# Scores of three attention blocks by turned one-pass products, and one block's scores moved forward

## The edit

For blocks 6 to 8 the scores are computed turned: the keys are the standing operand and x moves. VectorE rounds x and the keys to float32r (x_high_T, the high half of key_halves) and subtracts for the keys' low half, GpSimd subtracts for x's (x_low_T). The two halves of the keys lie side by side in the 128 columns of one standing operand. Four float32r products of 512 columns leave in out_ps[1] the scores of both key halves, one below the other; VectorE copies them to SBUF, TensorE transposes them back into att_ps[0], VectorE adds the halves and goes on as before, now behind the sixth h of the block. Block 5's scores are computed after the second gate step of block 2 in out_ps[1], and the down steps of block 2 are put in another order around that bank. In blocks 6 and 7 the first down step stands between the fourth and the fifth gate step. The float32 weights of the path for wide weights now lie in the integer weights' space.

```diff
+SPREAD = (6, 7)
+SCORED_EARLY = 5
+TURNED_FROM = 6
...
+        x_high_T = sb("x_high_T", [P, 2, MAX_TILES * D], F32R)
+        x_low_T = sb("x_low_T", [P, MAX_TILES * D], F32R)
+        key_halves = sb("key_halves", [P, DC, B - FIRST_TURNED, 2, M], F32R)
+        scores_T = sb("scores_T", [P, BLOCK], F32)
+        scores_sum = sb("scores_sum", [P, MAX_TILES, M], F32)
...
 # GpSimd
+            def x_lows(a, j):
...
+                at = (FIRST[a] + j) * D
+                nc.gpsimd.tensor_tensor(x_low_T[:, j * D:(j + 1) * D], xT[:, at:at + D], x_high_T[:, a % 2, j * D:(j + 1) * D].bitcast(F32),
+                                        ALU.subtract).then_inc(xlow_set, 1)
...
                     h_low(k, c)
+                    if TURNED_FROM < k + 4 < NB and 1 <= c <= MAX_TILES:
+                        x_lows(k + 4, c - 1)
+                    if k + 4 == TURNED_FROM and 2 <= c < 6:
+                        x_lows(k + 4, c - 2)
...
-                if k in (1, 3):
-                    split_ctx(2 + k // 2)
+                if k in (1, 4):
+                    split_ctx(2 + k // 4)
...
 # VectorE
+                if a >= TURNED_FROM:
+                    v.tensor_reduce(scores_sum[:], bank[:].rearrange("p (j h m) -> p j m h", h=2, m=M), AX.X, ALU.add).then_inc(halves_added, 1)
...
+            def split_keys():
...
+                v.tensor_copy(high, keys).then_inc(key_highs_set, 1)
+                dve.wait_ge(key_highs_set, 1)
+                v.tensor_tensor(low, keys, high.bitcast(F32), ALU.subtract).then_inc(keys_split, 1)
+            def x_highs(a):
...
+                v.tensor_copy(x_high_T[:, a % 2], xT[:, FIRST[a] * D:FIRST[a + 1] * D]).then_inc(xhigh_set, 1)
+            def copy_scores_T(a):
+                dve.wait_ge(sT_done, a - TURNED_FROM + 1)
...
+                v.tensor_copy(scores_T[:], out_ps[1][:, 0:BLOCK]).then_inc(sT_copied, 1)
...
                 h_of(k, 0)
+                if TURNED_FROM < k + 4 < NB:
+                    x_highs(k + 4)
                 h_of(k, 1)
+                if k == 2:
+                    split_keys()
...
+                if TURNED_FROM <= k + 3 < NB:
+                    copy_scores_T(k + 3)
...
                 h_of(k, 3)
+                if k + 4 == TURNED_FROM:
+                    x_highs(k + 4)
...
-                if pairs:
+                if late and k + 3 == SCORED_EARLY:
+                    row_max(k + 3, out_ps[1])
+                elif pairs:
                     norm_stats2(k + 2, 0)
...
-                if next3 and late:
+                if SCORED_EARLY < k + 3 < TURNED_FROM:
                     row_max(k + 3)
                 h_of(k, 5)
+                if next3 and k + 3 >= TURNED_FROM:
+                    row_max(k + 3)
+                if late and k + 3 == SCORED_EARLY:
+                    norm_stats2(k + 2, 0)
+                    norm_stats2(k + 2, 1)
...
 # TensorE
+            def score_turned(a):
+                pe.wait_ge(out_free, FIRST[a - 3])
+                pe.wait_ge(keys_split, 1)
+                pe.wait_ge(xhigh_set, a - TURNED_FROM + 1)
+                pe.wait_ge(xlow_set, MAX_TILES * (a - TURNED_FROM + 1))
+                for c in range(DC):
+                    for n, half in enumerate((x_high_T[:, a % 2], x_low_T[:])):
+                        last = mm(out_ps[1][:, 0:BLOCK].rearrange("p (j t) -> p j t", t=P),
+                                  key_halves[:, c, batch_of(a, 0) - FIRST_TURNED].rearrange("p h m -> p (h m)"),
+                                  half.rearrange("p (j c t) -> p j c t", c=DC, t=P)[:, :, c],
+                                  start=(c == 0 and n == 0), stop=(c == DC - 1 and n == 1))
+                last.then_inc(sT_done, 1)
+            def turn_back(a, bank=att_ps[0]):
+                pe.wait_ge(sT_copied, a - TURNED_FROM + 1)
+                for j in range(BLOCK_TILES[a]):
+                    last = nc.tensor.transpose(bank[:, j * P:(j + 1) * P], scores_T[:, j * P:(j + 1) * P], ident[:])
+                last.then_inc(s_done, 1)
...
                 gate_up(k, 1)
-                if next2 and not late:
+                if next3 and k + 3 <= SCORED_EARLY:
                     pe.wait_ge(s_added, k + 3)
                     score(k + 3, out_ps[1])
+                if next2 and not late:
                     transpose_probs(k + 2)
+                if TURNED_FROM <= k + 3 < NB:
+                    score_turned(k + 3)
...
                 gate_up(k, 3)
+                if k in SPREAD:
+                    down(k, 0)
                 gate_up(k, 4)
-                if next3 and late:
+                if next3 and k + 3 > SCORED_EARLY:
                     pe.wait_ge(x1_ready, FIRST[k + 2] // 2 + 1)
-                    score(k + 3)
+                    if k + 3 >= TURNED_FROM:
+                        turn_back(k + 3)
+                    else:
+                        score(k + 3)
...
-                    for c in range(HC):
-                        down(k, c)
+                    if k + 3 == SCORED_EARLY:
+                        for c in range(4):
+                            down(k, c, (0, 1))
+                        pe.wait_ge(s_added, k + 4)
+                        for c in range(4):
+                            down(k, c, (2, 3))
+                        down(k, 4)
+                        down(k, 5)
+                    else:
+                        for c in range(1 if k in SPREAD else 0, HC):
+                            down(k, c)
```

More of the change, by code:

```diff
@@ L49, in gated_cross_attention_and_ffn @@
     LAST = NB - 1
+    FIRST_TURNED = FIRST[TURNED_FROM] // TPB
     with ExitStack() as stack:
@@ L138, in gated_cross_attention_and_ffn @@
         wide_flag = sb("wide_flag", [1, 1], I32)
-        wgF_T = sb("wgF_T", [P, DC, HID], F32)
-        wuF_T = sb("wuF_T", [P, DC, HID], F32)
-        wdF_T = sb("wdF_T", [P, HC, D], F32)
+        wgF_T = wg_int[:].bitcast(F32).rearrange("p (c n) -> p c n", c=DC)
+        wuF_T = wu_int[:].bitcast(F32).rearrange("p (c n) -> p c n", c=DC)
+        wdF_T = wd_int[:].bitcast(F32).rearrange("p (c n) -> p c n", c=HC)
         gen_T = sb("gen_T", [P, D], F32)
@@ L174, in gated_cross_attention_and_ffn @@
         pv_done, pv_first, x1_first = sem("pv_done"), sem("pv_first"), sem("x1_first")
+        halves_added, key_highs_set, keys_split = sem("halves_added"), sem("key_highs_set"), sem("keys_split")
+        xhigh_set, xlow_set = sem("xhigh_set"), sem("xlow_set")
+        sT_done, sT_copied = sem("sT_done"), sem("sT_copied")
         x1_ready, xn2_ready = sem("x1_ready"), sem("xn2_ready")
@@ L489, in h_low @@
                 nc.gpsimd.tensor_tensor(hlo[:, c, 0:n], h32[:, c, 0:n], hhi[:, c, 0:n], ALU.subtract).then_inc(hlo_ready, 1)
+            def x_lows(a, j):
+                if j == 0:
+                    pool.wait_ge(xhigh_set, a - TURNED_FROM + 1)
+                    if a > TURNED_FROM:
+                        pool.wait_ge(sT_done, a - TURNED_FROM)
+                at = (FIRST[a] + j) * D
+                nc.gpsimd.tensor_tensor(x_low_T[:, j * D:(j + 1) * D], xT[:, at:at + D], x_high_T[:, a % 2, j * D:(j + 1) * D].bitcast(F32),
+                                        ALU.subtract).then_inc(xlow_set, 1)
             def pool_factors(m):
@@ L613, in row_max @@
                 h, lo = soft_half(a), soft_at(a)
+                if a >= TURNED_FROM:
+                    v.tensor_reduce(scores_sum[:], bank[:].rearrange("p (j h m) -> p j m h", h=2, m=M), AX.X, ALU.add).then_inc(halves_added, 1)
+                    dve.wait_ge(halves_added, a - TURNED_FROM + 1)
                 for j in range(n):
                     b = batch_of(a, j)
-                    last = v.scalar_tensor_tensor(out=scores[:, h, lo + j], in0=bank[:, j * M:(j + 1) * M],
+                    last = v.scalar_tensor_tensor(out=scores[:, h, lo + j],
+                                                  in0=scores_sum[:, j] if a >= TURNED_FROM else bank[:, j * M:(j + 1) * M],
                                                   scalar=rsqrt[:, 0, at + j:at + j + 1], in1=b_dot[:, b * M:(b + 1) * M],
@@ L627, in row_max @@
                 v.tensor_reduce(neg_max[:, h, lo:lo + n], scores[:, h, lo:lo + n], AX.X, ALU.max, negate=True).then_inc(max_ready, 1)
+            def split_keys():
+                cols = slice(FIRST_TURNED * M, ROWS)
+                dve.wait_ge(key_copied, 2)
+                high, low = key_halves[:, :, :, 0], key_halves[:, :, :, 1]
+                keys = key_T[:, :, cols].rearrange("p c (b m) -> p c b m", m=M)
+                v.tensor_copy(high, keys).then_inc(key_highs_set, 1)
+                dve.wait_ge(key_highs_set, 1)
+                v.tensor_tensor(low, keys, high.bitcast(F32), ALU.subtract).then_inc(keys_split, 1)
+            def x_highs(a):
+                dve.wait_ge(xT_in[a], 16)
+                if a >= TURNED_FROM + 2:
+                    dve.wait_ge(sT_done, a - 1 - TURNED_FROM)
```

(18 more changed lines are left out.)

## What the kernel has to compute

```python
ex, eother = layernorm(x) @ W.T + b, ctx @ W.T + b
align = softmax(einsum('bld,bmd->blm', ex, eother))
x = x + tanh(g_xattn) * einsum('blm,bmd->bld', align, ctx)
xn = layernorm(x)
h = silu(xn @ wg.T) * (xn @ wu.T)          # 768 wide
return x + tanh(g_ffn) * (h @ wd.T)
```

## Where the time went without the edit

| | before |
|---|---|
| device time, median of 3 runs | 176.38 us (176.27 to 181.05) |
| profiled execution: device time / span | 175.98 us / 174.2 us |
| PE busy | 165.6 us (95%) |
| DVE busy | 117.9 us (68%) |
| ACT busy | 117.1 us (67%) |
| POOL busy | 93.2 us (54%) |
| granted TensorE clock, mean | 0.996 |

### Profiler output for the unedited kernel

The page is one execution under the profiler, slowest core; times in us unless marked ns, Lnnn a source line. Parts: engine busy times, 40 slices in busy tenths (PEclk is TensorE's granted clock), DMA queues, the critical chain, the costliest instruction groups (busy, mean ns, idle before and its releaser), DMA issues.

```text
span 174.2 us, 3251 instructions
## 1 busy us (share of the span) xinstructions
PE 165.6 (95%) x1089; PEld 110.7 (64%) x1089; DVE 117.9 (68%) x312; ACT 117.1 (67%) x250; POOL 93.2 (54%) x214
## 2 busy tenths in 40 slices
PE   6999899999988999999999999999999998999992
PEld 2887688787634685577656775578456743764381
DVE  1789988578967977399539955795759633754423
ACT  3587845985986666985888597868797158705530
POOL 2000558654379567555874585566655855724650
PEclk9999999999999999999999999999999999999998
DMA  5999999920030071206030504033401420322003
GB/s 166 381 329 362 410 405 415 375 76 0 0 90 0 4 122 30 120 4 120 15 135 4 104 16 152 4 61 63 151 4 27 94 120 0 71 54 120 0 4 120
DMA packets 21345, 20.59 MB, mean 118 GB/s; under 512 B 16081, under 2 KB 17361, under 8 KB 21329
## 3 DMA queue, kind: packets, MB, share of 16 engines
q1 hardware_dynamic: 21184, 20.32, 36.7%
q10 hardware_dynamic: 144, 0.07, 0.2%
HBM read 12.39 MB, written 4.19 MB: 95 GB/s over the span
## 4 chain that ended last, share of the span: by engine, by line
ACT 30%; PE 29%; DVE 26%; issue 11%; POOL 2%; DVEq 0%; ACTq 0%
PE out_ps L969 7%; DVE h L711 7%; PE gate_ps L956 7%; ACT silu L358 6%; PE up_ps L956 6%; ACT hhi L364 6%; DVE xs L667 5%; DVE y_sb L723 5%; ACT probs L312 5%; ACT xn L339 4%; ACT L312 4%; DVE scores L616 3%; ACT row_hi L348 2%; PE att_ps L1012 2%; PE out_ps L881 2%
## 5 line engine op out<-in xcount | busy, mean ns | idle before, releaser
L489 POOL TENSOR_TENSOR hlo<-h,hhi 128x512 f16<-128x512 f32 (+1 forms) x54 | 59.8, 1111 | 49.6 <-ACT hhi L364 49.5
L711 DVE SCALAR_TENSOR_TENSOR h<-up_ps,silu 128x512 f32<-128x512 f32 (+1 forms) x54 | 33.7, 625 | 28.9 <-ACT silu L358 28.7
L364 ACT CAST hhi<-h 128x512 f16<-128x512 f32 (+1 forms) x54 | 30.6, 568 | 24.8 <-DVE h L711 24.8
L358 ACT ACTIVATE silu<-gate_ps 128x512 f32<-128x512 f32 (+1 forms) x54 | 29.4, 544 | 17.7 <-PE up_ps L956 17.7
L969 PE MATMUL out_ps<-wd_T,hhi 128*128 128x256 f16 x180 | 40.3, 273 | 0.3 <-POOL hlo L489 0.3
L969 PE MATMUL out_ps<-wd_T,hlo 128*128 128x256 f16 x180 | 40.3, 273 | 0.0
L956 PE MATMUL gate_ps<-xhi,wg_T 128*128 128x512 f16 (+1 forms) x108 | 29.7, 355 | 2.6 <-DVE h L711 1.9
L956 PE MATMUL gate_ps<-xlo,wg_T 128*128 128x512 f16 (+1 forms) x108 | 29.8, 356 | 0.1
L956 PE MATMUL up_ps<-xlo,wu_T 128*128 128x512 f16 (+1 forms) x108 | 29.6, 355 | 0.0
L956 PE MATMUL up_ps<-xhi,wu_T 128*128 128x512 f16 (+1 forms) x108 | 29.5, 355 | 0.0
L969 PEld LDWEIGHTS out_ps<-wd_T,hhi 128*128 128x128 f16 x180 | 17.6, 98 | 4.0 <-POOL hlo L489 1.1
(11 more groups left out here) (145 smaller groups left out, 223.8 us busy)
## 6 DMA issues: line engine op xcount, KB each, us to landing
xs<-in_x SPq DMA_DIRECT2D x7, 512.0 KB, 10.3
xT<-in_x_T SPq DMA_DIRECT2D x7, 512.0 KB, 11.1
out_y<-y_sb SPq DMA_DIRECT2D x6, 512.0 KB, 2.6
wg_int<-in_w_gate SPq DMA_DIRECT2D x1, 768.0 KB, 16.5
wu_int<-in_w_up SPq DMA_DIRECT2D x1, 768.0 KB, 17.3
wd_int<-in_w_down SPq DMA_DIRECT2D x1, 768.0 KB, 18.1
xs<-in_x SPq DMA_DIRECT2D x2, 256.0 KB, 3.5
xT<-in_x_T SPq DMA_DIRECT2D x2, 256.0 KB, 4.0
```

The costliest lines, as they stand in the source:

```text
L358: nc.scalar.activation(silu[:, c % 2, 0:n], gate_ps[c % 2][:, 0:n], ACT.Silu, scale=1.0 / (LN_SCALE * QUANT)).then_inc(gate_free, 1)
L364: nc.scalar.copy(hhi[:, c, 0:n], h32[:, c, 0:n]).then_inc(hhi_ready, 1)
L489: nc.gpsimd.tensor_tensor(hlo[:, c, 0:n], h32[:, c, 0:n], hhi[:, c, 0:n], ALU.subtract).then_inc(hlo_ready, 1)
L711: v.scalar_tensor_tensor(out=h32[:, c, 0:n], in0=up_ps[c % 2][:, 0:n], scalar=H_SCALE / (LN_SCALE * QUANT), in1=silu[:, c % 2, 0:n], op0=A ...
```

## Expected

TensorE was taken to bound the kernel where the change acts. Terms: 1.2 us (scores) + 0.5 (down step) - 0.3 (block 2) = 1.4 us off 176.4, so 175.0 us predicted, range 173.5 to 176.6.

## On the chip

Change in run time: +2.1%.

The changed kernel took 180.39 us, median of 6 runs (179.57 to 182.69), beside 178.55 us for the kernel before in the same runs (176.14 to 182.08); some executions of either kernel run several us longer than the rest, and the ratio, taken without them, is 1.0214 with an interval from 1.0173 to 1.0254, some 3.8 us more. So the changed kernel is slower; whether by more than 2% is not settled.

A forecast was written before the change was run, and what follows sets the result against it.

The forecast's parts named there:

- TensorE bounds the kernel, so the time follows the length of its stream: Between 97 and 115 us TensorE is busy for all 18.00 us at full clock; VectorE has over 5 us to spare.
- Turned products and transposes take 1.33 us instead of 1.73: Score slots of blocks 6 to 8: 0.88 us of products, about 0.45 of transposes; 1.2 us less for three blocks.
- Blocks 3 to 5 have room for VectorE's new passes: In blocks 3 to 5, VectorE's new passes, some 2.5 us a block, fit; no loss counted there.
- Some 2.5 us of new VectorE work a block: VectorE's x high half, key split, copy of turned scores and adding of halves, estimated by column counts.
- 0.3 us lost in block 2: Block 2, VectorE already busy 16.08 of 19.00 us, takes the key split and x's first high half: 0.3 us lost.
- A down step pulled forward in blocks 6 and 7 wins 0.5 us: In blocks 6 and 7 VectorE gets time to finish h; 0.5 of 0.7 us of gate-product waits counted as saved.
- The way to a slower kernel that the forecast named: Blocks 2 to 5: about half the new VectorE work delays h; some 5 us lost, 179.7 us; over 2% slower: 0.04.

The follow-up runs named there:

- the run with more waits: Changed kernel plus three always satisfied waits ahead of each step's low-half gate product from block 1 on (56 more TensorE instructions): 181.07 us, ratio 1.0172.

## Afterwards

### Why the forecast was wrong

The forecast was 175.0 us, 1.4 less than before; measured was a ratio of 1.0214, 3.8 us more. With equal starts the traces show a span longer by 1.8 us, and that has two causes, each shown by runs. The main one is that TensorE waits behind the new work of VectorE and GpSimd: with part of that work left out the body, from the first gate product to the last down product, was 2.53 us shorter, so it turned a gain of 1.94 us into a loss of 0.59. The other is a longer end, +1.40 us.

**The end, +1.40 us, which the forecast put at nothing.** The change takes 24 product records and as many weight loads off TensorE's queue. In both kernels nine packets of instructions, 0.15 MB together, come in on one queue during the run, and the last one now comes at 171.6 us, just behind the last product (171.24) and among the last four stores, instead of 3 us ahead of the last product. One store then took 1.88 us to issue instead of 0.45, and the end 4.72 us instead of 3.32. With 56 more instructions in TensorE's queue the changed kernel's end was back at 3.31 us; the old kernel with 48 fewer executed instructions of TensorE had an end of 5.12. So TensorE's stream moves the packet; but the changed kernel with side work left out had it another 0.9 us later with the same products, and why is open. The Trainium skill, Runtime: NRT & Kernel Launch, section Instruction fetch mechanics, states that instructions are refilled in blocks of 16 KiB and that crossing a block is mostly hidden; the trace agrees on the block (0.15 MB in nine packets), and this last packet was not hidden.

**The body: forecast -1.4, measured +0.59.** Step by step:

- *TensorE bounds the kernel, so the time follows the length of its stream.* Only as far as the other engines keep pace. In the old kernel, with 1.3 us of score products left out of each of blocks 4 and 5, the whole body was 0.04 us shorter: TensorE then waited for h and its low half.
- *Turned products and transposes take 1.33 us instead of 1.73.* They take 1.34, as forecast: the transposes 0.44 us, and the four products lengthen block 3, which has no wait, by 0.90. That block fell by 0.39 us, where 0.4 was forecast.
- *Blocks 3 to 5 have room for VectorE's new passes.* This is the step that failed. It read room from VectorE's share of busy time, and counted length, not place. Adding the halves and the scalings stand between the last h of a block and the chain of softmax, its split and y_sb; y_sb frees the bank that the turned products write. Before, y_sb began 0.96 us into block 5, now 2.30. TensorE's waits for that bank and for GpSimd, which makes x's low half ahead of h's and of a context half that attention needs, made blocks 4 and 5 18.71 and 19.07 us. With x's halves made for one block only and the scores of the key halves not added, they took 17.94 and 17.93, and the whole body 150.63 us instead of 153.16: this side work, with the slower scalings below, costs 2.53 us, and without it the change would have brought 1.94 in the body, more than the forecast's 1.4. How the 2.53 us are shared among the passes was not separated.
- *Some 2.5 us of new VectorE work a block.* Its listed passes were sized well (x's high half, the copy and the adding 0.68 us each), but a change of place was missed: the four scalings of the scores now read the added halves (scores_sum) in SBUF instead of PSUM. One of the four then took up to 1.19 us beside 0.27 to 0.29 before, while GpSimd ran its 1.16 us subtraction; four took 2.06 us instead of 0.85. The Trainium skill, SBUF — State Buffer, section Who interferes with whom, states that a VectorE instruction with two SBUF inputs contends with a GpSimd instruction that reads SBUF, and that whichever comes second is blocked until the first has ended; the trace agrees, with a delay of 0.9 us, near GpSimd's 1.16.
- *0.3 us lost in block 2.* It gained 0.36 us (19.74 to 19.38): two waits of gate products for h, 0.66 and 0.48 us before, are gone. That block 5's early scores fill that time is argued; no run took them out.
- *A down step pulled forward in blocks 6 and 7 wins 0.5 us.* Block 7 gained 0.32 us; block 6 lost 0.50, most of it in one wait of 0.42 us for h, and with the side work left out it took 16.89 us against 16.95 before. So even without that loss the two blocks bring 0.4 us; no run took the pulled step out alone.

The way to a slower kernel that the forecast named, new VectorE work ahead of what gate products wait for, was the right kind of mechanism at half the size and mostly at another place: the turned products, the attention products and the down steps wait, and 2.5 us were lost instead of 5. The forecast gave this way little weight.

**What stays open is the start.** The recorded ratio stands for about 2 us more than the traces with equal starts show. Of that, 0.3 us is device time outside the span (2.12 us after, 1.80 before). The rest fits the start, which took from 18.1 to 22.9 us in profiles of the same changed kernel; the executions that gave the ratio were not traced, so this is argued. An estimate: with the body and the end as traced, the spans of the executions in the ratio (177.4 to 178.8 us) leave starts of 19.5 to 20.9 us, and the old kernel's quick spans (173.9 to 174.3) leave 18.0 to 18.4. Up to the first gate product the change alters no instruction's order, and one execution of the changed kernel started as early as before's; whether late starts come more often with it was not settled.

### What to carry to other kernels

Room on a side engine counts only at the place where a pass stands: look for what stands behind it in that engine's order, and whether the busy engine waits for that. In a kernel written out at full length, compare the end after the last product as well: a few dozen instructions more or less move the last instruction packet, and here that was worth 1.4 to 1.8 us. And taking products off a busy TensorE pays only down to the next engine's pace: in the old kernel 1.3 us less in each of two blocks gave 0.43 and 0.02 us there, and 0.04 us over the whole body.

### What the runs showed of the hardware

In this kernel the start depends on when TensorE's products reach their full pace, and this differs from execution to execution. Eight score products took 1.91 us at 9.56 us in the first profile of the changed kernel and 1.10 us at 7.71 in the second, each line from its own timeline:

```profile
9.56 1.91 PE L954 MATMUL att_ps<-key_T,xT 128*128 128x64 f32 x8
```

```profile
7.71 1.10 PE L954 MATMUL att_ps<-key_T,xT 128*128 128x64 f32 x8
```

In the run with more waits the clock fell back. TensorE had sat idle for 1.52 us until x's transpose landed, and the granted clock of the stretch from 15.3 to 25.4 us was 0.50, the lower of its two levels (1.2 GHz); it rose behind that stretch, in which TensorE had been busy for 9.79 of 10.10 us. The two lines are of its timeline and of its busy time by stretch:

```profile
13.51 0.63 PE L954 MATMUL out_ps<-key_T,xT 128*128 128x64 f32 x4 [1.52 <-DMA xT<-in_x_T]
```

```profile
15.30:25.40 10.10, 9.79 (x37) 7.86 (x36) 7.33 (x34) 6.42 (x15) 2.19 (x4) 0.50 1.01 375
```

In the first profile, the slow products from 6 to 16 us stand beside a granted clock of 1.00: the products' length told the pace there, and the clock's record did not.
